# A fused attention and expert kernel: VectorE's order, the first layer's biases, and the bf16 products without a reader

### Which function is being tuned?

```python
h = tok_ref(x, ...)                                   # 36 tokens an image, normalized
h = concatenate([h, txt], axis=1)                     # (64, 164, 128)
# first layer, on _layernorm(h)
qkv = x @ Wqkv.T + bqkv                               # biases on q, k and v
q, k = _rope(q), _rope(k)                             # pairs of channels turned by cos and sin
h = h + softmax(q @ k.T * SCALE) @ v @ Wproj.T + bproj
# second layer, on _layernorm(h)
x1 = layernorm(x, ln1_g, ln1_b)
x = x + softmax(...) @ wo                             # no biases, no rope
# experts
x2 = layernorm(x, ln2_g, ln2_b)
gate_v, gate_i = top_k(softmax(x2 @ wr), 2)
gate_v = gate_v / sum(gate_v)
pos = cumsum(one_hot) - one_hot, read at each choice  # place of a choice in its expert's list
keep = pos < C
y = gelu(buf @ w1 + b1) @ w2 + b2
out = x + sum over the two choices of y * gate_v * keep
```

### What was edited?

Five things are done together:

- All bf16 products without a reader are left out.
- The choice of the two experts of a token (top_two) is split: the two maxima and their indices move from the end of a first-layer heavy half to the place in the next second-layer half behind the light image's statistics; the one-hot rows (one_hot) follow its normalizing. TensorE's counting products move from ahead of the last scores to behind the turning of the light image, and into another bank.
- The first layer's biases go into the projections: a normalized token's last channel is minus the sum of the others, so its row of the weights is subtracted from the others once, and that row, with ones against it, carries the bias. VectorE's addition of ropeb goes away, and the copy of the values passes from VectorE to ScalarE.
- The next image's normalizing on VectorE stands between the light image's two pairs of maxima, in place of ahead of all four.
- The weights of the two choices are worked out once behind the loop, in place of four small VectorE operations and one of ScalarE for each image.

```diff
@@ TensorE @@
                 pe.wait_ge(xT_ready[p], c2(n, a))
-                if not first(n) and a == 1:
-                    pe.wait_ge(cnt_read[p], c1(n - 1))
                 for g in range(4):
                     pe.matmul(bank(p, g // 2, 128, (g % 2) * N, (g % 2 + 1) * N), (wqk0 if a == 0 else wqk1)[:, g, :],
-                              xhT[p][:, :], start=True, stop=True)
+                              (imT if a == 0 else xhT)[p][:, :], start=True, stop=True)
...
                         scores(hp, ha, hn, 0, 1)
                         scores(hp, ha, hn, 1, 0)
-                    if not first(lnum):
-                        counts(lp, lnum - 1)
-                    if heavy:
                         scores(hp, ha, hn, 1, 1)
                     pe.wait_ge(xh_ready[lp], c2(lnum, 1))
                     turn(lp, 0, xh[lp], xT_ps[lp])
+                    if not first(lnum):
+                        counts(lp, lnum - 1)
                     project(lp, 1, lnum)
-                    idle_products(lp, 2)
                     for s in range(2):
                         for i in range(2):
                             max_scores(lp, 1, lnum, s, i)
-                            if heavy and s == 1:
-                                idle_products(hp, 1 + 1 * i)
                         if heavy and s == 0:
                             weighted(hp, ha, hn)
-                            idle_products(hp, 2)
...
                     if heavy:
                         weighted(hp, ha, hn)
-                        idle_products(hp, 1)
...
                 if more:
                     max_turn(lp, la, lnum)
-                    if heavy:
-                        idle_products(hp, 2 if la == 1 else 1)
@@ ScalarE @@
-                    act.activation(xhT[p][:, :], bank(p, 0, 128, 0, N), ACT.Identity).then_inc(xT_ready[p], 1)
+                    act.activation(imT[p][0:H - 1, :], bank(p, 0, H - 1, 0, N), ACT.Identity).then_inc(xT_ready[p], 1)
...
                 if heavy:
                     exponentials(hp, ha, hn, 0, 1)
+                if la == 0 and more:
+                    act.wait_ge(rope_step[lp], lnum * 2 + 1)
+                    copy_values(lp, v_ready0)
+                if heavy:
                     exponentials(hp, ha, hn, 1, 0)
...
                     copy_logits(hp, hn - 1)
-                    act.wait_ge(idx_ready[hp], c1(hn - 1))
-                    act.activation(e2[hp][:, :], dif[hp][:, :], ACT.Exp).then_inc(e2_ready[hp], 1)
@@ VectorE @@
-                    if m == 0:
-                        dve.wait_ge(rope_step[p], n * 3 + 1)
-                        dve.tensor_tensor(rt[p][:, 0:4, :], rt[p][:, 0:4, :], ropeb[:, :, :], ALU.add).then_inc(rope_step[p], 1)
-                dve.wait_ge(rope_step[p], n * 3 + 3)
+                dve.wait_ge(rope_step[p], n * 2 + 2)
                 dve.tensor_tensor(qkb[p][:, :, :], rt[p][:, 0:4, :], rt[p][:, 4:8, :], ALU.add).then_inc(qkb_ready[p], 1)
-                dve.tensor_tensor(va[p][:, :, :, 0:HD],
...
                 if la == 1:
                     add_residual(lp, 0, lnum)
                     statistics(1, lp, lnum, h1)
+                    if not first(lnum):
+                        top_two(lp, lnum - 1)
                     normalize(1, lp, lnum, h1, 1, xh, xh_ready)
                     if not first(lnum):
-                        read_counts(lp, lnum - 1)
+                        one_hot(lp, lnum - 1)
                     if next_image:
                         look_at_image(heavy[0], heavy[2] + 1)
                     if not first(lnum):
+                        read_counts(lp, lnum - 1)
                         find_slots(lp, lnum - 1)
-                    if next_image:
-                        normalize_image(heavy[0], heavy[2] + 1)
...
-                if more:
-                    for s in range(2):
+                for s in range(2):
+                    if more:
                         for i in range(2):
                             maxima(lp, la, lnum, s, i)
+                    if s == 0 and next_image:
+                        normalize_image(heavy[0], heavy[2] + 1)
...
-                if heavy and heavy[1] == 0 and not first(heavy[2]):
-                    top_two(heavy[0], heavy[2] - 1)
```

More of the change, by code:

```diff
@@ L83, in program @@
         ropet = sb("ropet", [128, 8, N])
-        bqk0 = sb("bqk0", [128, 8])
-        ropeb = sb("ropeb", [128, 4, N])
         wqk0 = sb("wqk0", [128, 8, 128])
         wv0 = sb("wv0", [128, 128])
-        bv0 = sb("bv0", [HALF, H])
         wo0 = sb("wo0", [128, 2, H])
@@ L119, in program @@
         rs = [two(f"rs{l}", [HALF, 2, 2]) for l in ln]
+        imT = two("imT", [128, N])
         xhT = two("xhT", [128, N])
@@ L143, in program @@
         row_u, now_u, soon_u, expert_u, wait_u = (tab[0:1, t, :].bitcast(U32) for t in range(5))
+        lastqk = cut(0, 0, 8 * H)[0:H - 1, :].rearrange("p (g c) -> p g c", g=8)
+        lastv = cut(0, 8 * H, H)[0:H - 1, :]
         sums = two("sums", [128, BLOCKS, 32])
@@ L150, in program @@
         i8 = two("i8", [HALF, 2, 8], U32)
-        dif = two("dif", [HALF, 2])
-        e2 = two("e2", [HALF, 2])
+        dif = sb("dif", [HALF, 2 * B])
         ix = two("ix", [HALF, 2, 2])
@@ L159, in program @@
         pos = two("pos", [HALF, 2, 2])
-        keep = two("keep", [HALF, 2, 2])
         mnp = two("mnp", [HALF, 2, 2])
@@ L164, in program @@
         off = two("off", [HALF, 2, 2])
-        gt = two("gt", [HALF, 2, 2])
         store = sb("store", [128, 2 * B * H])
@@ L170, in program @@
         gate = sb("gate", [HALF, 2 * B * 2])
+        weight = [t[:, :, :].rearrange("p t e -> p (t e)") for t in before]
         with ExitStack() as early:
@@ L269, in program @@
         ohs_ready = sems("ohs_ready")
-        e2_ready = sems("e2_ready")
+        weight_step = sem("weight_step")
         cnt_ps = sems("cnt_ps")
@@ L275, in program @@
         scu_ready = sems("scu_ready")
-        gate_done = sems("gate_done")
+        gate_done = sem("gate_done")
         scat_out = sems("scat_out")
@@ L304, in program @@
         consts = [
-            (trif[:, :], tri), (ropet[:, :, :], rope), (bqk0[:, :], b_qk0),
-            (wqk0[:, :, :], w_qk0), (wv0[:, :], w_v0), (bv0[:, :], b_v0.broadcast_to([HALF, H])), (wo0[:, :, :], w_o0),
+            (trif[:, :], tri), (ropet[:, :, :], rope),
+            (wqk0[0:H - 1, :, :], w_qk0[0:H - 1]), (wqk0[H - 1:H, :, :], b_qk0),
+            (lastqk, w_qk0[H - 1:H].broadcast_to([H - 1, 8, H])), (wv0[0:H - 1, :], w_v0[0:H - 1]),
+            (wv0[H - 1:H, :], b_v0), (lastv, w_v0[H - 1:H].broadcast_to([H - 1, H])), (wo0[:, :, :], w_o0),
             (wqk1[:, :, :], w_qk1), (onerow[:, :], one_row), (wv1[:, :], w_v1),
@@ L540, in _ @@
             pe.wait_ge(memset_done, 1)
-            pe.wait_ge(tables_step, 6)
+            pe.wait_ge(tables_step, 2)
             pe.wait_ge(consts_in, 16 * len(consts))
@@ L567, in project @@
                 pe.wait_ge(xT_ready[p], c2(n, a))
-                if not first(n) and a == 1:
-                    pe.wait_ge(cnt_read[p], c1(n - 1))
                 for g in range(4):
                     pe.matmul(bank(p, g // 2, 128, (g % 2) * N, (g % 2 + 1) * N), (wqk0 if a == 0 else wqk1)[:, g, :],
-                              xhT[p][:, :], start=True, stop=True)
+                              (imT if a == 0 else xhT)[p][:, :], start=True, stop=True)
                 for t in range(2):
-                    ins = pe.matmul(bank(p, t, HALF, 2 * N, 2 * N + H), xhT[p][:, t * HALF:(t + 1) * HALF],
+                    ins = pe.matmul(bank(p, t, HALF, 2 * N, 2 * N + H), (imT if a == 0 else xhT)[p][:, t * HALF:(t + 1) * HALF],
                                     (wv0 if a == 0 else wv1)[:, :], start=True, stop=True)
@@ L583, in project_partners @@
                     ins = pe.matmul(bank(p, g // 2, 128, (g % 2) * N, (g % 2 + 1) * N), wqk0[:, g, :],
-                                    xhT[p][:, :], start=True, stop=True)
+                                    imT[p][:, :], start=True, stop=True)
                 ins.then_inc(qkv_ps[p], 1)
@@ L593, in max_scores @@
                     pe.wait_ge(qkb_ready[p], c2(n, a))
+                    if a == 1 and not first(n):
+                        pe.wait_ge(cnt_read[p], c1(n - 1))
                 else:
@@ L622, in weighted @@
                 ins.then_inc(o_ps[p], 1)
[L624 to L628, removed]
             def out_project(p, a, n):
@@ L652, in counts @@
                 o0, o1 = ohs[p][:, 0, :], ohs[p][:, 1, :]
[L653 to L657, removed]
+                pe.matmul(bank(p, 2, HALF, 2 * H, 2 * H + E), trib[:, :], o0, start=True, stop=True)
+                pe.matmul(bank(p, 2, HALF, 2 * H + E, 2 * H + 2 * E), allb[:, :], o0, start=True, stop=False)
+                pe.matmul(bank(p, 2, HALF, 2 * H + E, 2 * H + 2 * E), trib[:, :], o1, start=False, stop=True)
```

(75 more changed lines are left out.)

### What does the profiler show before the change?

One profiled execution on the slowest core, in us unless ns is written; L12 is line 12 of the kernel. 1 busy time (PEld: TensorE's weight loads), 2 busy tenths in 40 slices (PEclk: granted clock), 3 DMA queues, 4 the chain that ended last, 5 costly groups with the idle time before them and its releaser, 6 DMA issues.

```text
span 2871.9 us, 66295 instructions
## 1 busy us (share of the span) xinstructions
PE 2287.6 (80%) x19725; PEld 1869.2 (65%) x19726; DVE 1832.1 (64%) x5459; ACT 1064.3 (37%) x2544; POOL 1496.6 (52%) x1834
## 2 busy tenths in 40 slices
PE   3648899888888898888898889888866777777750
PEld 3436677766667776767676677766755777777750
DVE  3347777777777777777777777777763334444448
ACT  0014344344334434344444444443333444444430
POOL 0224655555555555565656655555554445555540
PEclk9769999999999989999999999999988999999985
DMA  7870000000000000000000000000014444411126
GB/s 184 192 140 12 19 12 12 12 12 12 17 11 11 12 12 13 13 9 9 10 10 14 8 9 9 9 10 12 8 40 119 141 139 130 123 53 27 25 49 194
DMA packets 182118, 133.01 MB, mean 46 GB/s; under 512 B 43036, under 2 KB 161385, under 8 KB 182088
## 3 DMA queue, kind: packets, MB, share of 16 engines
q10 hardware_dynamic: 89760, 62.00, 9.2%
q1 hardware_dynamic: 55752, 58.56, 6.7%
q0 software_dynamic: 36576, 12.07, 2.2%
HBM read 78.98 MB, written 68.51 MB: 51 GB/s over the span
## 4 chain that ended last, share of the span: by engine, by line
PE 38%; DVE 21%; issue 15%; POOL 9%; DVEq 6%; ACT 5%; SPq 3%; DMA 2%; ACTq 1%; POOLq 0%
PE ps L561 7%; PE ps L759 5%; PE ps L620 5%; PE ps L766 4%; DVE rt L1268 4%; PE ps L571 4%; POOL slots_x L1010 3%; PE ps L627 3%; PE ps L601 3%; DVEq L1407 2%; POOL rs L965 2%; DVE qkb L1276 2%; DVE stat L1150 2%; ACT big L807 2%; PE ps L634 2%
## 5 line engine op out<-in xcount | busy, mean ns | idle before, releaser
L561 PE MATMUL ps<-qm,keys 128*82 128x164 f32 x4096 | 672.8, 315 | 25.9 <-DVE qm L1321 24.4
L807 ACT ACTIVATE big<-ps 82x656 f32<-82x656 f32 x512 | 362.9, 709 | 738.4 <-PE ps L561 738.4
L561 PEld LDWEIGHTS ps<-qm,keys 128*82 128x82 f32 x4096 | 579.8, 158 | 85.8 <-issue 57.5
L1180 DVE TENSOR_REDUCE mx<-ps 82x4 f32<-82x656 f32 x512 | 413.6, 835 | 163.3 <-PE ps L601 152.4
L1010 POOL DMA_INDIRECT slots_x<-x,scu x256 | 366.7, 1433 | 110.8 <-issue 110.8
L905 ACT ACTIVATE big<-ps,b1c 128x128 f32<-128x128 f32 x912 | 262.2, 368 | 347.9 <-PE ps L759 347.1
L1060 POOL DMA_INDIRECT choice_y<-big,eu x228 | 239.8, 1052 | 288.7 <-DVE big L1403 133.6
L759 PE MATMUL ps<-big,keys 128*128 128x128 f32 x1824 | 257.6, 286 | 140.8 <-DVE big L1396 137.7
L759 PEld LDWEIGHTS ps<-big,keys 128*128 128x128 f32 x1824 | 227.9, 197 | 158.1 <-issue 154.5
L1029 POOL TENSOR_TENSOR qk<-rt 128x656 f32<-128x656 f32 x64 | 143.6, 2244 | 338.8 <-DVE rt L1268 338.8
L1393 DVE COPY keys<-spare 128x512 f32 x228 | 142.7, 626 | 205.7 <-issue 132.6
(11 more groups left out here) (175 smaller groups left out, 3671.6 us busy)
## 6 DMA issues: line engine op xcount, KB each, us to landing
spare<-in_w SPq DMA_DIRECT2D x128, 256.0 KB
slots_x<-zeros ACTq DMA_DIRECT2D x4, 5289.0 KB, 55.2
big<-slots_x ACTq DMA_DIRECT2D x228, 64.5 KB
choice_y<-zeros ACTq DMA_DIRECT2D x32, 328.0 KB
store<-in_x SPq DMA_DIRECT2D x64, 108.0 KB
big<-choice_y ACTq DMA_DIRECT2D x16, 320.0 KB
spare<-choice_y ACTq DMA_DIRECT2D x16, 320.0 KB
slots_x<-x,scu POOLq DMA_INDIRECT x256, 4.0
```

What stands on the lines that cost most here:

```text
L561: ins = pe.matmul(bank(p, j, HALF, g * N, (g + 1) * N), keys[p][:, j, g, s * HALF:(s + 1) * HALF], qm[p][:, g, :], start=True, stop=True)
L807: act.activation(pT[p][:, s, 4 * half:4 * half + 4, :].rearrange("p (b g) n -> p b (g n)", b=2), R[p][0:HALF, 2 * half:2 * half + 2, 0:2 * ...
L1180: dve.tensor_reduce(mx[p][:, s, :].rearrange("p (g j r) -> p j g r", g=2, j=4)[:, b:b + 2, :, HD], R[p][0:HALF, b:b + 2, 0:2 * N].rearrang ...
```

### How long did it take before?

| what | before |
|---|---|
| time, median of 3 runs | 2880.99 us (2873.3 to 2888.45) |
| the profiled execution: time, span | 2873.76 us, 2871.9 us |
| busy: PE, PEld, DVE | 2287.6, 1869.2, 1832.1 us |
| busy: POOL, ACT | 1496.6, 1064.3 us |
| stretch of 800 to 1200 us (in the loop): PE, DVE, POOL, ACT busy | 358.0, 291.4, 230.3, 161.4 us of 400 |
| granted clock in that stretch | 0.93 |

### Faster or slower?

Run time went up by 4.0%.

The change made the kernel slower: 2994.31 us (median of 4 runs, 2985.37 to 3004.24) against 2877.14 us (4 runs, 2870.29 to 2888.45), a ratio of 1.0404 with a 95% interval of 1.0355 to 1.0453. The profiled execution took 2993.56 us with a span of 2991.8 us, 119.9 us more than before.

The account below looks back on a forecast made before the run. The loop's chain alternating between TensorE (busy 358 of 400 us) and short VectorE and ScalarE steps was the bound. Gains of 1.5, 0.7 and 0.6 less 0.6 us made 2.2 us a turn, 70 us in 32 turns: 2812 us (2750 to 2920).

Parts of the forecast that it names:

- 2.3 us a turn on the chain: Loop: products without a reader delay the next scores by 0.85 us per second-layer half, 0.32 us per first-layer half.
- The price of the clock: Loop: earlier scores run longer at the lower clock level; half of 1.7 us a turn taken off, leaving 1.5 us gained.
- the strongest way to the other side: Loop: clock rises later, 16 more slow score instructions in 64 second-layer halves, 147 us, 2958 us; slower by over 0.5%: 0.27.
- the larger tables: Start of the kernel: loading larger tables was to change the time by within some us of nothing.
- 0.7 us for the biases: First-layer halves: dropping the 0.84 us bias addition between two rotary products saves 0.35 us each, 0.7 us a turn.
- 0.6 us for the choice of experts: Loop: moving the choice out of 1.95 us before the residual addition saves 0.6 us, as TensorE ends nearly as late.
- minus 0.6 us for the counting products: Loop: counting products ahead of the light projection wait for one-hot rows, losing 0.3 us in two halves, 0.6 us.
- the weights of the choices: Behind the loop: working them out once was to change the time by within some us of nothing.

### Why was the prediction wrong?

I forecast a gain of 70 us (2812 us, range 2750 to 2920 us), all of it in the loop over the images. The kernel lost 117 us (2877.14 to 2994.31 us). In the profiled executions the loss of 119.9 us lies in three places: 19.2 us in the loop, taken from its first to its last score product; 60.4 us ahead of the loop; 38.7 us in the experts' blocks; some 2 us elsewhere. Of the miss of 190 us the loop makes 89 us, the start 60 us and the blocks 39 us.

The main cause is TensorE's clock in the loop: without the bf16 products that nobody reads, it stands at its lower level so often that the loop loses 148.4 us, more than the 129.6 us that the new order and the biases give it. With these products put back and the first layer's tables loaded in parts of 112 and 15 rows, the kernel took 2774.24 us, 3.5% less than before; with the tables loaded in parts alone it took 2928.99 us, 1.9% more than before (2884.61 us beside them). The two sizes, 148.4 and 129.6 us, hold for this way of taking the change apart and no other: in the order of before, leaving the products out cost the loop 18.6 us, and the new order on top of that 0.2 us.

- **The main cause: without the products the clock falls, 148.4 us.** The prediction took the products for 2.3 us a turn on the chain (a turn is two images, the loop has 32), took 0.85 us a turn off for the slower clock, and counted a gain of 1.5 us. The price of the clock is the term that failed. The time the products stood in the way was real: TensorE's stretch from the end of the projection to the next second-layer scores fell from 8.4 us (1003.89 to 1012.30 us) to 7.1 us (1007.71 to 1014.84 us). But TensorE was busy for 7.4 us of the one stretch and 3.8 us of the other, and in the other the clock fell. In the new order the loop takes 1959.5 us without the products and 1811.1 us with them, at a granted clock of 0.85 and 0.98: 4.6 us a turn lost in place of 1.5 us gained. In the order of before, taking them out alone costs 18.6 us (0.6 us a turn); that rests on two profiled executions, and the whole kernel took 11.5 us more in the median (2896.08 against 2884.61 us). The prediction read the level of the clock from one half where it was low; in the trace before, the first eight score instructions of a half took under 1.6 us, so ran at the upper level, in 98 of 128 halves, against 16 after and 120 with the products put back.

  I had named the clock as the strongest way to the other side, at 147 us, with a chance of 0.27 for a slower kernel. That 147 us lies so near 148.4 us is luck: it stood for 1024 more score instructions at the lower level, all in second-layer halves. In the traces 911 of the 4096 ran there without the products and 41 with them, 361 of these 870 in first-layer halves, and the output projections behind them slowed too (8 instructions in 1.37 to 1.72 us in one turn, 0.88 to 0.96 us with the products).

- **The start: transfers of 127 rows, 60 us.** The prediction put the larger tables "within some us of nothing". That step failed: I looked at their bytes and not at their shape. The change loads two tables of 127 rows and 508 KB and two small ones through SyncE's queue, ahead of the second half of the images. Issued as 112 and 15 rows, same bytes, the first score product came at 188.3 us in place of 247.6 us (187.2 us before), and the kernel took 2928.99 us in place of 2994.31 us. The trace's packets of the two large tables ran one behind another for 50 us, never more than two at a time; in parts of 112 and 15 rows up to 13 ran at once, for 15 us. The Trainium skill, page "DMA: Bandwidth & Descriptors", section "Why a DMA increments its semaphore by 16 and not by 1", says that the sizes of the slowest dimension on both sides set over how many of the 16 engines a transfer is spread: the largest number up to 16 that divides both, so one for 127 rows and 16 for 128. The packets agree with it, though their records do not name the engine.

- **The order and the biases, under-sized.** I counted 0.7 us for the biases, 0.6 us for the choice of experts and minus 0.6 us for the counting products: 0.7 us a turn, 22 us. With the products in place the new order, the biases and the weights of the choices together bring 129.6 us (loop of 1940.7 us before, 1811.1 us with them), 4.1 us a turn; no run takes them apart. The clock has a part in it here too, as it rises from 0.95 to 0.98: the same products, counted without those nobody reads, keep TensorE busy for 1548.6 us before and 1484.7 us then, 63.9 us less. Without the products they bring nothing: 1959.3 us in the old order, 1959.5 us in the new. The two parts of the change are not independent, and I added them up as if they were. What the new order saves is lost again to the clock, which is 0.87 in the old order without the products and 0.85 in the new: the first eight score instructions ran at the upper level in 47 of 128 halves in the one and in 16 in the other.

- **The experts' blocks, 38.7 us, not in the prediction at all.** I took code that the diff doesn't touch for unchanged in time. The diff shortens VectorE's program ahead of it by 44 instructions as counted in the programs, VectorE's sequencer pauses 0.2 us longer at the head of each turn of four blocks (57 turns, some 12 us), and the granted clock is 0.94 in place of 0.98 (27.5 us more of TensorE's time for the same products). With 44 memsets ahead of the blocks, and the tables loaded in parts, pauses and clock went back: the blocks took 610.9 us, at 0.98; with 22 memsets 618.2 us, at 0.98; each is one run. The pauses are shown to go with the place; the lower clock went with them in all seven kernels (0.94 to 0.96 with the long pauses, 0.98 with the short ones), but that the longer gap causes it wasn't tried by itself. With the products put back the blocks took 636.2 us with the same long pauses, so what the place costs is 18 to 40 us by these executions.

What held: the direction of the rest. Taking the bias, the choice of experts and the weights of the choices off VectorE's part of the chain is together a gain, once the products are kept and the tables split (2774.24 us, 0.9647 of before, 95% interval 0.9611 to 0.9683).

### What carries over to other kernels?

Products that only keep TensorE's clock up are to be judged by the duration of the real products behind them, at either level, not by the time that they stand on the chain; and they are to be tried again after each change of order, since here the loop was 19 us shorter with them in one order and 148 us in the other. Look at the number of rows of every new transfer in a queue that others wait behind: here 127 rows cost 59 us that 112 and 15 rows did not. Where a stage that the change doesn't touch gets slower, compare its chain of waits row by row before calling it chance; a few instructions put ahead of it can tell.

### What was not expected of the hardware?

- A 508 KB transfer of 127 rows held SyncE's queue for 17 to 43 us (16.86 us behind the one; 25.29 us behind the other, and 17.71 us more, with a 64 KB table of 127 rows in between). Its packets of 4 KB ran one behind another, never more than two at a time. Issued as 112 and 15 rows, the two tables' issues took 3.10 and 1.59 us, the row behind the first 2.06 us, and up to 13 packets ran at once.
- VectorE's sequencer pauses 0.13 or 0.22 us, and 0.03 or 0.16 us, at the same two instructions, depending on how many instructions stand ahead in its stream (566, or 588 and 610, as counted in the programs). Over 57 turns of the experts' blocks, with what the clock then did, that is 636 to 651 against 611 to 618 us.
- The granted clock in the loop was 0.95 (before), 0.85 (after), 0.98 (after, with the products put back and the tables split) and 0.87 (before, without the products). The loop took 1940.7, 1959.9, 1811.1 and 1959.3 us: what the products are worth depends on the order of the rest.
